# Even spread of the self attention's products, and a prologue in another order

## The edit

With `g` the group whose quads run, the front works on group g+1 and the back on group g-1.

- The projections of queries and keys take eight quads (2 to 9) instead of four (6 to 9), each product halved into the two sets of weights. The values follow at quads 12 to 15 instead of 11 to 14.
- The norm runs one group further ahead: its mean square is taken for group g+2 and its scaled tokens are ready before the quads begin. The expert masks are applied at quads 0 and 2 instead of 4 and 5.
- The output product moves from quad 5, in two places of it, to quads 10 and 11. The first sequence of a group is combined (`post`) three quads later (`put_off`).
- VectorE's and ScalarE's work on the rotary embedding, the split and the values moves with it. The cross attention's front starts at quad 3 of the last group instead of 7 (not shown in the diff).
- In the prologue, 24 products that nobody reads follow the norm's product, the keys of the first group are projected into banks 4 and 5, the look-up of the rotary tables stands after the first of the four projections instead of the second, the second half of the keys is stacked from ScalarE's DMA queue, and the norm of group 1 is made ahead of the quads.

```diff
-        def __init__(self, own, score, mask, value, unit, place, first, post, head, together=1, warm=0):
+        def __init__(self, own, score, mask, value, unit, place, first, post, head, together=1, put_off=lambda u: 0, warm=0):
...
+            self.post_at = {(u + 1) * self.unit - 1 + VALUE + put_off(u): u for u in range(self.units)}
...
-                m = n - VALUE
-                if m >= 0 and (m + 1) % self.unit == 0:
-                    self.wait(eng, "ctx_ready", m + 1)
-                    self.post(eng, m // self.unit)
+                if n in self.post_at:
+                    self.wait(eng, "ctx_ready", (self.post_at[n] + 1) * self.unit)
+                    self.post(eng, self.post_at[n])
...
+    WARM = 24
...
     def stack_rows(eng, stack, parts, which, part, first, step, stacked):
...
-                            lambda q: q % 2 == 0, post, spread_head)
-            def project(eng, g, i, half):
+                            lambda q: q % 2 == 0, post, spread_head, put_off=lambda u: 3 if u and u % GROUP == 0 else 0)
+            def qk_bank(g, i, half):
+                return bank[(6 if g or i == 0 else 4) + half]
+            def project(eng, g, i, half, e):
...
-                    eng.wait_ge(s["xv_ready"].sem, s["xv_ready"].upto(g, 1))
-                    eng.wait_ge(s["xl_ready"].sem, s["xl_ready"].upto(g, 1))
-                if i == 0 and g:
-                    for out_of in (s["v_out_a"], s["v_out_d"]):
-                        eng.wait_ge(out_of.sem, out_of.upto(g - 1, GROUP // 2))
-                    if g >= 2:
-                        eng.wait_ge(s["x_done"].sem, s["x_done"].upto(g - 2, half + 1))
-                if i == 1:
+                    ready = s[("xv_ready", "xl_ready")[e]]
+                    eng.wait_ge(ready.sem, ready.upto(g, 1))
+                if e == 0 and i == 0 and g:
+                    out_of = s[("v_out_d", "v_out_a")[half]]
+                    eng.wait_ge(out_of.sem, out_of.upto(g - 1, GROUP // 2))
+                    if half:
+                        ready, n = (norm, g + 1) if g + 1 < GROUPS else (next_norm, 0)
+                        eng.wait_ge(ready.dev_ready.sem, ready.dev_ready.upto(n, 1))
+                if e == 0 and i == 1 and g:
...
-                product(eng, bank[6 + half], [(w_qk[:, e, c, col:col + P], xe[:, e, c, :])
-                                              for e in range(2) for c in range(FC)]).then_inc(s["proj_ready"].sem, 1)
+                for c in range(FC):
+                    mm = eng.matmul(qk_bank(g, i, half), w_qk[:, e, c, col:col + P], xe[:, e, c, :], start=e == 0 and c == 0,
+                                    stop=e == 1 and c == FC - 1)
+                if e:
+                    mm.then_inc(s["proj_ready"].sem, 1)
...
             def on_act(b):
...
             def values(eng, g, b):
...
-                    eng.wait_ge(s["rot_part"].sem, s["rot_part"].upto(g, 6 + 2 * b))
+                    eng.wait_ge(s["rot_part"].sem, s["rot_part"].upto(g, (6 if g else 2) + 2 * b))
+                    if g >= 2:
+                        eng.wait_ge(s["x_done"].sem, s["x_done"].upto(g - 2, b + 1))
...
-            def mean(eng, g, of=norm, group=None):
-                if g:
-                    eng.wait_ge(s["v_out_a"].sem, s["v_out_a"].upto(g - 1, GROUP // 2))
-                of.tensor(eng, g if group is None else group)
+            def following(g):
+                return (norm, g + 1) if g + 1 < GROUPS else (next_norm, 0)
+            def mean(eng, g):
+                eng.wait_ge(s["v_out_a"].sem, s["v_out_a"].upto(g if g == 0 else g - 1, GROUP // 2))
+                of, n = following(g)
+                of.tensor(eng, n)
...
             def output(eng, g, m):
...
-                    eng.wait_ge(s["v_out_d"].sem, s["v_out_d"].upto(min(g + 1, GROUPS - 1), GROUP // 2))
-                    eng.wait_ge(s["v_out_a"].sem, s["v_out_a"].upto(min(g + 1, GROUPS - 1), GROUP // 2))
-                    if g + 2 <= GROUPS:
-                        ready = norm.dev_ready if g + 2 < GROUPS else next_norm.dev_ready
-                        eng.wait_ge(ready.sem, ready.upto((g + 2) % GROUPS, 1))
-                    else:
-                        eng.wait_ge(s["cross_taken"].sem, s["cross_taken"].upto(0, 2))
-                        eng.wait_ge(s["cross_v_out"].sem, s["cross_v_out"].upto(0, QUAD))
+                if g + 2 < GROUPS:
+                    eng.wait_ge(s["rot_part"].sem, s["rot_part"].upto(g + 2, 6 + 2 * m))
+                elif g + 2 == GROUPS:
+                    eng.wait_ge(s["cross_taken"].sem, s["cross_taken"].upto(0, 2))
+                    eng.wait_ge(s["cross_v_out"].sem, s["cross_v_out"].upto(0, QUAD))
+                else:
+                    eng.wait_ge(s["x_done"].sem, s["x_done"].upto(g - 1, m + 1))
...
             def pe_front(eng, g, at, slot):
-                if (at, slot) == (2, 0):
-                    mean(eng, g)
-                elif slot == 0:
-                    if 6 <= at < 10:
-                        project(eng, g, (at - 6) // 2, (at - 6) % 2)
-                    elif 11 <= at < 15:
-                        values(eng, g, at - 11)
+                if slot == 0:
+                    if at == 2 and g:
+                        mean(eng, g)
+                    if 2 <= at < 10:
+                        project(eng, g, (at - 2) // 4, (at - 2) // 2 % 2, at % 2)
+                    elif at >= 12:
+                        values(eng, g, at - 12)
...
             def pe_back(eng, g, at, slot):
-                if at == 5 and slot in (0, 2):
-                    output(eng, g, slot // 2)
+                if at in (10, 11) and slot == 0:
+                    output(eng, g, at - 10)
...
             def rotated(eng, g, i, half):
...
-                                      bank[6 + half].rearrange("p (b n) -> p b n", n=SEQ),
+                                      qk_bank(g, i, half).rearrange("p (b n) -> p b n", n=SEQ),
...
+            def scaled(eng, g):
+                for ready in (s["xv_ready"], s["xl_ready"]):
+                    eng.wait_ge(ready.sem, ready.upto(g, 1))
+                of, n = following(g)
+                of.scaled(eng, n)
             def dve_front(eng, g, at, slot):
-                if (at, slot) == (1, 1):
-                    norm.summed(eng, g)
-                elif (at, slot) == (3, 0):
-                    if g:
-                        eng.wait_ge(s["xv_ready"].sem, s["xv_ready"].upto(g - 1, 1))
-                        eng.wait_ge(s["xl_ready"].sem, s["xl_ready"].upto(g - 1, 1))
-                    norm.scaled(eng, g)
-                elif 7 <= at < 11 and slot == 1:
-                    rotated(eng, g, (at - 7) // 2, (at - 7) % 2)
-                elif at in (8, 10) and slot == 2:
-                    combined(eng, g, (at - 8) // 2)
-                elif at in (9, 11) and slot == 2:
-                    split.rest(eng, g, (at - 9) // 2)
-                elif at in (11, 13) and slot == 0:
-                    split.low(eng, g, (at - 11) // 2)
-                elif at in (12, 14) and slot == 0:
-                    take_values(eng, g, at - 12)
+                if (at, slot) == (1, 1) and g:
+                    of, n = following(g)
+                    of.summed(eng, n)
+                elif (at, slot) == (3, 1) and g:
+                    scaled(eng, g)
+                elif at in (4, 6, 8, 10) and slot == 1:
+                    rotated(eng, g, (at - 4) // 4, (at - 4) // 2 % 2)
+                elif at in (6, 10) and slot == 2:
+                    combined(eng, g, (at - 6) // 4)
+                elif at in (7, 11) and slot == 2:
+                    split.rest(eng, g, (at - 7) // 4)
+                elif at in (9, 13) and slot == 0:
+                    split.low(eng, g, (at - 9) // 4)
+                if at in (13, 15) and slot == 0:
+                    take_values(eng, g, at - 13)
...
             def dve_back(eng, g, at, slot):
-                if at in (5, 6) and slot == 2:
-                    add(eng, g, at - 5)
+                if at in (11, 12) and slot == 0:
+                    add(eng, g, at - 11)
...
             def act_front(eng, g, at, slot):
...
-                    if at == 0:
-                        if g == 1:
-                            came(eng, "x_rest")
-                        norm.square(eng, g)
-                    elif at == 2:
-                        norm.inverse_root(eng, g)
-                    elif at in (9, 11):
-                        split.high(eng, g, (at - 9) // 2)
-                    elif at in (10, 12):
-                        split.middle(eng, g, (at - 9) // 2)
-                    if at in (13, 15):
-                        take_values(eng, g, at - 12)
+                    if at == 0 and g:
+                        if g + 1 == GROUPS:
+                            eng.wait_ge(s["x_done"].sem, s["x_done"].upto(0, FC))
+                        of, n = following(g)
+                        of.square(eng, n)
```

(54 more changed lines are left out.)

## The program it belongs to

```python
x = rms_norm(hidden_states, ln_in_w)
mixed = jnp.where(vm, x @ v_qkv, x @ l_qkv)
q, k, v = jnp.split(mixed, 3, axis=-1)
q, k, v = (heads(q, NH, HD), heads(k, NH, HD), heads(v, NH, HD))
q, k = apply_rotary(q, k, position_ids, l)
ctx = sdpa(q, k, v, causal=True)
ctx = ctx.transpose(0, 2, 1, 3).reshape(b, l, H)
attn_out = jnp.where(vm, ctx @ v_dense, ctx @ l_dense)
hidden_states = residual + attn_out
ci = rms_norm(hidden_states, ln_post_cross_w)
...   # cross attention, gated feed-forward layer, and three more layers
```

## Baseline

| | |
|---|---|
| time, median of 3 runs | 1254.28 us (1252.04 to 1257.71) |
| profiled execution: its time, its span | 1261.22 us, 1259.6 us |
| mean granted TensorE clock, share of full | 0.937 |
| TensorE busy (matmul) | 1054.8 us, 84% |
| VectorE busy | 690.1 us, 55% |
| ScalarE busy | 621.1 us, 49% |
| GpSimd busy | 341.3 us, 27% |
| HBM read and written | 20.23 MB and 2.10 MB |

### One profiled run, no edit

How to read it: one execution, slowest core, us unless ns; L and a number is a source line. 1 busy time by engine, 2 the same in 40 slices (tenths; PEclk the granted TensorE clock), 3 DMA queues, 4 the chain that set the end, 5 groups by cost and what they waited for, 6 DMA issues and landing times. The chain is left out here.

```text
span 1259.6 us, 18513 instructions
## 1 busy us (share of the span) xinstructions
PE 1054.8 (84%) x5899; PEld 669.5 (53%) x5920; DVE 690.1 (55%) x2068; ACT 621.1 (49%) x2048; POOL 341.3 (27%) x282
## 2 busy tenths in 40 slices
PE   3577877777788887999998989998997879987985
PEld 1334454444345444788886345545545547765663
DVE  2557484757478776746543265546446623533564
ACT  1245354445477666443432264535435446644775
POOL 4033333234444346511010141312314230002210
PEclk9778898988889988999999999999999989998998
DMA  5303030212422102000002000000000000000001
GB/s 205 100 1 101 1 98 4 69 33 52 146 60 59 52 1 101 1 1 0 0 1 68 14 3 9 2 1 9 1 1 1 2 21 1 1 21 34 1 18 50
DMA packets 32746, 42.32 MB, mean 34 GB/s; under 512 B 2576, under 2 KB 27792, under 8 KB 32528
## 3 DMA queue, kind: packets, MB, share of 16 engines
q1 hardware_dynamic: 31808, 40.38, 10.1%
q10 hardware_dynamic: 848, 0.83, 0.2%
HBM read 20.23 MB, written 2.10 MB: 18 GB/s over the span
## 5 line engine op out<-in xcount | busy, mean ns | idle before, releaser
L469 POOL TENSOR_TENSOR p<-p,recip 128x512 f32<-128x512 f32 x192 | 207.7, 1082 | 499.3 <-DVE recip L498 499.0
L459 ACT ACTIVATE p<-masked,nmax 128x128 f32<-128x128 f32 x512 | 198.8, 389 | 236.3 <-DVE nmax L485 235.3
L510 DVE COPY pt<-pair 128x512 f32<-128x512 f32 x192 | 131.0, 683 | 127.8 <-PE pair L442 126.9
L442 PE MATMUL pair<-ident,p 128*128 128x128 f32 x768 | 125.3, 291 | 0.7 <-POOL p L469 0.7
L459 ACT ACTIVATE p<-pair,nmax 128x128 f32<-128x128 f32 x256 | 90.9, 375 | 61.4 <-DVE nmax L491 55.3
L442 PEld LDWEIGHTS pair<-ident,p 128*128 128x128 f32 x768 | 93.8, 148 | 49.9 <-issue 35.5
L359 PE MATMUL pair<-xe,w_part 128*128 128x512 f32 x480 | 116.4, 393 | 2.5 <-DVE hid L1335 2.2
L359 PE MATMUL pair<-hid_part,w_part 128*128 128x512 f32 x456 | 115.3, 390 | 3.2 <-DVE x_t L1831 2.3
L359 PEld LDWEIGHTS pair<-xe,w_part 128*128 128x128 f32 x480 | 89.9, 188 | 23.8 <-DVE hid L1335 3.2
L359 PEld LDWEIGHTS pair<-hid_part,w_part 128*128 128x128 f32 x456 | 85.2, 188 | 22.8 <-issue 5.2
L459 ACT ACTIVATION_READ_ACCUMULATOR p<-masked,nmax 128x1 f32 x512 | 95.7, 187 | 0.0
(11 more groups left out here) (209 smaller groups left out, 1808.6 us busy)
## 6 DMA issues: line engine op xcount, KB each, us to landing
q_stack<-parts SPq DMA_DIRECT2D x36, 128.0 KB
k_stack<-parts SPq DMA_DIRECT2D x36, 128.0 KB
weights_b<-parts SPq DMA_DIRECT2D x36, 128.0 KB
weights_a<-parts SPq DMA_DIRECT2D x24, 128.0 KB
context<-in_ctx SPq DMA_DIRECT2D x8, 256.0 KB, 4.4
weights_a<-in_w SPq DMA_DIRECT2D x2, 1024.0 KB, 7.0
out_x<-x_t SPq DMA_DIRECT2D x4, 512.0 KB, 3.1
x_t<-in_x SPq DMA_DIRECT2D x1, 1536.0 KB, 11.7
```

Source lines behind the costliest of these rows:

```text
L442: mm = eng.transpose(t_pair[:, m % 2, h * SEQ:(h + 1) * SEQ], self.p[:, m % (TURN + 1), h, :], ident[:])
L459: e = eng.activation(self.p[:, n % (TURN + 1), h, :], src, ACT.Exp, bias=self.nmax[:, n % 2, h:h + 1], scale=scale, accum_out=self.sums[:, ...
L469: eng.tensor_tensor(self.p[:, m % (TURN + 1)], self.p[:, m % (TURN + 1)], self.recip[:, m % (TURN + 1)].unsqueeze(2).to_broadcast([P, QUAD ...
L510: eng.tensor_copy(self.pt[:, m % self.depth].rearrange("p h k -> p (h k)"), t_pair[:, m % 2, :]).then_inc(s["pt_ready"].sem, 1)
```

## On the chip

Change in run time: -3.6%.

The changed kernel takes 1208.81 us (median of 4 runs, 1206.9 to 1213.27) against 1253.82 us for the kernel before in the same comparison: a ratio of 0.9642, 95% interval 0.9607 to 0.9677. The profiled execution took 1208.38 us, with a span of 1206.6 us and a mean granted clock of 0.955.

What follows compares the result with a forecast made beforehand. No engine is full in the first 320 us; TensorE's idle time there ends on VectorE's work. 1254 us less 28 us of idle time and 11 us of prologue gave 1215 us, between 1193 and 1238.

Steps and rivals of the forecast that it cites:

- halves over eight quads, the later output product and the later values take the waits away: Self attention: each TensorE wait on VectorE's context combining (11.3 us), value copies (8.3) and stacked keys (7.2) gets a quad's slack.
- 28 of TensorE's 58 idle us go: Self attention, 60 to 320 us: TensorE stands idle for 58 us, and 28 us of that go.
- turns inside the quads: Self attention: the 30 us of TensorE idle time that stay are turns between engines inside the quads.
- the clock only as a way to lose: Self attention: without bursts TensorE's clock sinks from 0.86 to 0.69, kernel about 1265 us; slower by over 0.5%: chance 0.07.
- the prologue gives 11 us: Prologue: idle banks for keys, earlier look-up and two queues bring first scores from 58.29 to about 47 us, 11 us less.
- the unread products cost nothing: Prologue: the products that nobody reads lie in idle time and cost nothing.

## Afterwards

### Why the forecast time came out, though its reasons held only in part

**The main cause.** In the kernel before, TensorE's output product came late, and right behind it the first projection needed masks that came late too. The change took both holds away together. The kernel gained 45 us (1253.82 to 1208.81 us in the medians). The two profiled executions lie 53 us apart, as that of the kernel before ran 7 us over its median; of these 53 us, 46.2 lie in the self attention, which went from 264.0 to 217.8 us. At quads 5 and 6 of a group the output product had to follow one quad behind the combination of the last sequence: waits of up to 3.7 us, then 16 passes (MATMUL records) in one quad. In group 1 the first eight took 6.71 us, at the lower level of the clock, and the second eight 3.60 us. The first projection, behind it, had to follow GpSimd's expert masks. Group 0 has no output product in front, and there the profile shows this wait as "issue": TensorE starts 0.1 us after the second mask ends, at 76.70 us. Timeline of the kernel before, group 0 and then group 1:

```profile
74.58 2.12 POOL L911 TENSOR_TENSOR xe<-norm_xn,expert 128x1024 f32<-128x1024 f32 x1
76.80 5.25 PE L352 MATMUL pair<-xe,weights_a 128*128 128x512 f32 x8 [5.25 <-issue]
```

```profile
131.53 0.39 PE L413 MATMUL pair<-weights_b,weights_a 96*128 96x128 bf16 x4
135.32 6.71 PE L352 MATMUL pair<-mixed,weights_a 128*128 128x512 f32 x8 [3.41 <-DVE mixed L735]
```

In group 1 the masks ended at 140.91 us, while TensorE was still at the output product, which hid them. With the output products of the first two groups alone moved to quads 10 and 11, the kernel took 1244.4 us: quad 5 of group 1 fell from 10.9 to 1.5 us, and quad 6 rose from 5.6 to 11.8 us, since TensorE now stood for the masks until 137.65 us. With the norm and the masks one group ahead, but those output products at quad 5 and the projections in lumps (whole products at quads 6 to 9, as before), it took 1245.1 us. With both, and the projections still in lumps, it took 1217.8 us. Groups 1 and 2, which took 139.1 us together before, took 128.2 us with the output products moved, 137.3 us with the norm ahead and 112.4 us with both: 10.9, 1.8 and 26.7 us less. In group 1, 12.2 of its 13.3 us lie in quads 5 and 6. The later values came with the moved output product and were not tried apart. The kernel with both is 36 us under the kernel before. The other 10 us of its self attention lie in groups 0 and 3, and the kernel with the norm ahead, which also has the third output product in its new place, gives them alone (124.9 us before, 114.8 us with it, 114.9 us with both).

**That halves over eight quads, the later output product and the later values take the waits away: in part.** The forecast put the three side by side and had no term for the norm one group ahead. Putting only the projections back in lumps cost 9 us (1217.8 us). In group 1 quads 7 to 9 take 15.1 us with lumps and 9.5 us without, but quads 4 to 6 take 6.4 and 10.0 us; the whole group takes 56.5 and 53.2 us. What gave the most is that the output product and the masks got slack at the same time.

**That 28 of TensorE's 58 idle us go: right in size.** Idle time in the self attention fell from 59.6 to 30.8 us, by 28.8 us; the wait for the combined context fell from 11.3 to 0.9 us, and the wait for stacked keys went away. The wait for the copied values of the odd groups only fell from 8.3 to 3.8 us. What stays is not only turns inside the quads, as the forecast had it: 8.4 us are TensorE's wait for the squares of the norm.

**The term that was missing: TensorE's busy time.** The same products took 187.2 us instead of 204.4, 17.2 us less, and the granted clock over the stage rose from 0.86 to 0.93 of full. The forecast held busy time fixed and named the clock only as a way to lose, by sinking without bursts. It rose, since the clock falls where TensorE stands idle. Two neighbouring stretches of 5 us in the changed kernel (stretch, its length, TensorE's busy time; the clock is the last column but two):

```profile
98.00:103.00 5.00, 0.60 (x6) 0.38 (x5) 5.00 (x26) 4.13 (x17) 2.68 (x2) 0.83 0.49 154
103.00:108.00 5.00, 5.00 (x20) 3.42 (x21) 1.32 (x10) 1.97 (x10) 1.33 (x2) 0.50 0.50 164
```

TensorE was busy for 0.60 of 5 us and then worked for 5 us at 0.50, the lower of its levels (1.2 GHz). The Trainium skill says in "TensorE: Matmul & The Clock Gate", section "What's actually happening", that half rate is the default state, and activity releases it. By that rule fewer stops mean a higher clock, and the trace agrees (0.86 to 0.93). Filling waits of the kernel before with unread products raised the clock too, to 0.91, but brought little: the kernel took 1251.8 us, 0.26% less (interval 0.04 to 0.48%), though those products took time of their own.

**That the prologue gives 11 us: wrong, it gave nothing.** The step counted on two queues and an earlier start to bring the first scores from 58.29 to about 47 us; they came at 54.70 us, and the first masked maximum at 57.76 us. Against the profiled execution of the kernel before (59.06 us) that is 1.3 us. But the two kernels that kept its prologue, one with unread products in the waits of the quads and one with the output products moved and the values a quad later, reached that maximum at 56.02 and 56.13 us:

```profile
56.02 0.29 DVE L485 CUSTOM_DVE_ANT_0 masked<-pair,causal 128x128 f32<-128x128 f32 x1 [9.32 <-PE pair L413]
```

There the 32 passes that project the first group's queries and keys took 15.7 and 16.3 us, in the profiled execution of the kernel before 18.5 us. So the step started from an execution with a long prologue, and the new prologue is rather 1.7 us longer than the old one. What holds it is first the transfer. Busy share and rate of the DMA engines between 28 and 60 us of the changed kernel, in 40 slices:

```profile
DMA  0000004445555555555555555555400000000000
GB/s 0 0 0 0 0 0 116 95 164 177 173 175 173 186 178 186 181 183 184 181 188 181 183 173 181 173 181 179 136 9 0 0 0 0 0 0 0 10 0 0
DMA packets 3265, 3.15 MB, mean 99 GB/s; under 512 B 192, under 2 KB 3264, under 8 KB 3264
```

The 3.15 MB move at about 180 GB/s from 33 to 51.5 us, with two queues and with one alike: with all stacks on one queue the last landed at 51.8 us. The Trainium skill has this in "DMA: Bandwidth & Descriptors", section "Issuing engines are not separate DMA queues": DMAs of all issuing engines share the same 16 engines, and a second issuer saves only time of issue. The trace agrees, and it shows a cost: while both queues issued, SyncE's six DMAs took 1.2 us each to issue, against 0.7 us for the twelve before, and ScalarE spent 2.84 and 3.16 us on issue. That delayed ScalarE's copies of the values and the norm of group 1 behind them, and with one queue the first masked maximum came at 55.8 instead of 57.8 us (one profile of each). That norm, moved ahead of the quads by the change, is the other part of the miss: the first scores start at 54.7 us, behind its product on TensorE, and their masked maximum waits for its scaling until 57.8 us.

**That the unread products cost nothing: right, and they bring little.** Without them, in one execution, the first projection's eight passes took 6.40 us instead of 3.67, and the first scores came 0.95 us later.

So the sum (28 us and 11 us off, 1215 us) landed near 1208.81 us because a missing gain of about 17 us and a false one of 10 us or more partly cancelled, which is luck. The 28.8 and 17.2 us are themselves read from an execution of the kernel before that ran over its median, so both may be somewhat too large.

**What stays open.** The stages behind the self attention became 5.5 us shorter, nearly all of it in the cross attention, whose quads the change does not touch: 152 us at a granted clock of 0.91 before, 145 us at 0.95 after. The kernel with the norm ahead and the output products at quad 5 has the same cross attention and took 150 us at 0.92. Why the clock differs there was not tried. In all, the part behind the self attention takes 930.9 to 931.1 us in the changed kernel and in three built from it (projections in lumps; no unread products; one queue for the stacks), and 935.2 to 936.5 us in the kernel before and in the three others, so this is more than one odd execution.

### What to carry to other kernels

A wait that the profile names at one instruction can hide a second one for the next instruction behind it: before an order is changed for one wait, ask when the operands of the instruction after it are ready, since here, in the two groups where both act, one move alone gave 10.9 us, the other 1.8 us and both together 26.7 us. When idle time goes from an engine whose clock follows its activity, count its busy time as a term too (17 us beside 29 us here). Before a second queue is used, see how long the bytes take at the rate of the trace, and how far the issue runs ahead of the last landing: here 3.15 MB at 180 GB/s filled the stretch, one queue had issued everything by 48.2 us for a last landing at 51.8 us, and a second queue left the rate as it was. And where a stage's time moves from execution to execution, look at it in more than one trace before a sum starts from it.

### What the hardware showed that was not expected

VectorE instructions with two SBUF inputs were held by GpSimd ones. Timeline of the changed kernel's prologue, then the same operation in the kernel before, where GpSimd was idle:

```profile
25.20 2.73 POOL L611 TENSOR_TENSOR expert<-mixed 128x1524 bf16<-128x1524 f32 x1
...
27.43 1.04 DVE L852 TENSOR_TENSOR projected<-rot_c,rot_s 128x512 f32<-128x512 f32 x1
...
28.23 1.57 POOL L613 TENSOR_SCALAR expert<-expert 128x1536 bf16<-128x1536 bf16 x1
28.39 1.95 DVE L853 TENSOR_TENSOR projected<-rot_c,rot_s 128x512 f32<-128x512 f32 x1
```

```profile
34.28 0.69 DVE L838 TENSOR_TENSOR projected<-rot_c,rot_s 128x512 f32<-128x512 f32 x1
```

The second sum took 1.95 us instead of 0.69 and ended at 30.34 us, 0.54 us after GpSimd's end at 29.80 us. The first, of the same shape, took 1.04 us and also ended 0.54 us after the GpSimd instruction that it met, which ended at 27.93 us. The Trainium skill, "SBUF — State Buffer", section "SBUF: two separate sides", says that such a pair shares ports under an exclusive lock that the first to start holds for its whole instruction; the trace agrees. So the earlier start of the rotation in the prologue met GpSimd's work on the masks of the other groups and lost 1.3 us to it on the second sum.
